# The causal pattern of the first query tile, added by VectorE instead of by an identity product on TensorE

### What does this kernel compute?

```python
gate = jnp.einsum('bnhd,bshd->bhsn', kmean, q)
...
_, idx = jax.lax.top_k(gate, min(TOPK, N))
sel = jnp.any(idx[..., None] == chunk_ids, axis=-2)
allowed = sel[:, :, :, pos // CHUNK]
causal = pos[:, None] >= pos[None, :]
mask = allowed & causal[None, None]
scale = HEAD_DIM ** (-0.5)
scores = jnp.einsum('bshd,bthd->bhst', q, k) * scale
scores = jnp.where(mask, scores, -jnp.inf)
probs = jax.nn.softmax(scores, axis=-1)
```

### Which lines change?

The two identity products of the first query tile go, one for each head. The single reduction over both heads becomes one operation a head, which adds the bf16 table to the scores in PSUM, writes the sum back in place, and takes the row minimum. The identity products of the second tile stay.

```diff
-                nc.vector.tensor_reduce(nm[q][:, 0:2], s2[:, :, 0:P], AX.X, ALU.min)
+                for h in range(2):
+                    own = s2[:, h, 0:P]
+                    nc.vector.tensor_tensor_reduce(out=own, in0=own, in1=cau_bf[:, :], scale=1.0, scalar=3.0e38,
+                                                   op0=ALU.add, op1=ALU.min, accum_out=nm[q][:, h:h + 1])
...
-                    mm(bk[:, 0:P], qt[:, q, h, 0:P], kt[:, g % 2, 0:P], start=True, stop=False)
-                    mm(bk[:, 0:P], id_bf[:, :], cau_bf[:, :], start=False, stop=True)
+                    mm(bk[:, 0:P], qt[:, q, h, 0:P], kt[:, g % 2, 0:P], start=True, stop=True)
```

### Where does the old version spend its time?

One profiled execution on the slowest core, in us unless ns is written; L12 is line 12 of the kernel. 1 busy time (PEld: TensorE's weight loads), 2 busy tenths in 40 slices (PEclk: granted clock), 3 DMA queues, 4 the chain that ended last, 5 costly groups with the idle time before them and its releaser, 6 DMA issues.

```text
span 368.8 us, 7012 instructions
## 1 busy us (share of the span) xinstructions
PE 292.1 (79%) x2030; PEld 254.0 (69%) x2031; DVE 236.3 (64%) x868; ACT 225.9 (61%) x617; POOL 187.4 (51%) x192
## 2 busy tenths in 40 slices
PE   1897899899999899999989999999885033566640
PEld 0776789798898888989888898898775023234420
DVE  3477668754557787575778756586746554187890
ACT  2687998778687878868787896878682110110000
POOL 4466676667368656466865645695700206100054
PEclk9999999999999999999999999999999656589995
DMA  7992050624000000000000000000000002400011
GB/s 252 384 307 54 2 100 16 116 32 85 0 2 3 1 2 1 0 0 0 0 0 0 0 2 1 2 2 2 0 3 1 0 0 77 157 2 1 0 43 71
DMA packets 6250, 15.85 MB, mean 43 GB/s; under 512 B 784, under 2 KB 3024, under 8 KB 6224
## 3 DMA queue, kind: packets, MB, share of 16 engines
q0 software_dynamic: 2192, 7.15, 8.4%
q1 hardware_dynamic: 3184, 7.36, 5.5%
q10 hardware_dynamic: 848, 1.03, 0.9%
HBM read 17.60 MB, written 2.13 MB: 53 GB/s over the span
## 4 chain that ended last, share of the span: by engine, by line
PE 43%; DVE 20%; ACT 16%; issue 12%; POOL 4%; DMA 3%; DVEq 2%; ACTq 0%; POOLq 0%
PE banks L960 8%; PE banks L995 7%; PE banks L977 5%; ACT pp L427 4%; PE banks L1006 3%; PE banks L966 3%; PE banks L996 3%; ACT qs L383 3%; PE banks L975 2%; ACT oT_hi L376 2%; PE banks L953 2%; DVE pp L507 2%; PE banks L986 2%; POOL scratch_rows L353 2%; ACT pp L434 2%
## 5 line engine op out<-in xcount | busy, mean ns | idle before, releaser
L276 POOL TENSOR_TENSOR qs<-qs,tab_sb 128x512 f32<-128x512 f32 (+1 forms) x48 | 53.7, 1119 | 43.4 <-ACT qs L383 43.4
L995 PE MATMUL banks<-pp,values 128*128 128x256 f32 x128 | 40.7, 400 | 7.8 <-ACT pp L427 6.4
L279 POOL TENSOR_TENSOR qs<-qs 128x512 f32<-128x512 f32 x32 | 41.6, 1300 | 9.4 <-DVE qs L507 5.2
L382 ACT ACTIVATE qs<-banks 64x512 f32<-64x512 f32 (+1 forms) x48 | 25.1, 523 | 33.6 <-PE banks L960 27.5
L977 PE MATMUL banks<-kt,qs 128*128 128x264 f32 x128 | 42.5, 414 | 0.0
L327 POOL TENSOR_TENSOR experts<-experts,tern_h 128x512 f16<-128x512 f16 (+1 forms) x32 | 39.9, 1249 | 1.8 <-DVE tern_h L617 1.8
L1006 PE MATMUL banks<-w_hi,oT_hi 128*128 128x256 f32 x128 | 38.3, 299 | 1.9 <-DVE oT_lo L507 1.9
L1006 PE MATMUL banks<-w_lo,oT_hi 128*128 128x256 f32 x128 | 35.5, 278 | 0.0
L1006 PE MATMUL banks<-w_hi,oT_lo 128*128 128x256 f32 x128 | 35.5, 277 | 0.0
L507 DVE TENSOR_TENSOR oT_lo<-banks,oT_hi 128x512 fp32r<-128x512 f32 x32 | 22.1, 692 | 15.9 <-ACT oT_hi L376 15.9
L449 ACT ACTIVATE pp<-pp,small 128x256 f32<-128x256 f32 x64 | 32.1, 502 | 0.0
(11 more groups left out here) (170 smaller groups left out, 886.7 us busy)
## 6 DMA issues: line engine op xcount, KB each, us to landing
experts<-in_masks_dram POOLq DMA_DIRECT2D x8, 512.0 KB, 6.0
experts<-in_wq_dram SPq DMA_DIRECT2D x4, 512.0 KB, 12.8
experts<-in_wo_dram SPq DMA_DIRECT2D x2, 512.0 KB, 12.5
spill<-in_wo_dram SPq DMA_DIRECT2D x2, 512.0 KB, 11.9
rows<-in_x_dram SPq DMA_DIRECT2D x1, 768.0 KB, 13.4
xscore<-scratch_rows SPq DMA_DIRECT2D x2, 264.0 KB, 3.6
xscore<-scratch_rows ACTq DMA_DIRECT2D x2, 264.0 KB, 4.0
experts<-in_wk_dram SPq DMA_DIRECT2D x1, 512.0 KB, 4.5
```

The lines of the kernel that those rows point to most:

```text
L276: nc.gpsimd.tensor_tensor(sw, sw, (sin_sb if width == 1 else sinq_sb)[:, :].unsqueeze(1).to_broadcast([P, width, S]), ALU.mult).then_inc(s ...
L279: nc.gpsimd.tensor_tensor(dst, dst, sw, ALU.add).then_inc(rotation_done, 1)
L995: mm(ot[:, h * S:(h + 1) * S], values[:, 0, g * D:(g + 1) * D], pT[:, h, 0:S], start=True, stop=False)
```

### What were the times without the change?

| | before |
|---|---|
| median of the timed runs | 370.17 us |
| the profiled execution: time, span | 370.65 us, 368.8 us |
| TensorE busy, 24 to 272 us of the span | 55.81 of 61, 58.45 of 61, 60.49 of 63, 59.09 of 63 us |
| VectorE busy, the same four stretches | 41.35, 42.09, 44.90, 42.31 us |
| ScalarE busy, the same four stretches | 51.12, 47.93, 51.11, 49.17 us |
| granted TensorE clock there | 1.00 in all four |
| identity products of the first tile (L976) | 64, with a median duration of 219 ns |

### Did it help?

Change in run time: +1.1%.

The changed kernel takes 374.21 us (median of 4 runs, 373.89 to 375.77), against 370.32 us for the kernel before on the same chip: a ratio of 1.0111, with a 95% interval of 1.0092 to 1.013. It is slower by 1.1%, where 365 us was forecast. The profiled execution took 375.77 us, its span 374.0 us.

A forecast was written before the change was run, and what follows sets the result against it. The prediction took TensorE to set the pace inside the attention loop. From 370.2 us it subtracted 6 us for the dropped products and added 1 us for VectorE, giving about 365 us, range 362.0 to 368.0.

The forecast's parts named there:

- The step that failed: Attention loop: TensorE sets the pace almost without a gap; VectorE is on the chain at the first step and in the tail.
- The products' worth: Two identity products dropped in each of 32 steps, 64 in all: 3.8 to 7.7 us, of which 6 us was taken.
- The price of a product: On TensorE's chain, each dropped identity product is worth 0.06 to 0.12 us, counting a faster product after it.
- The 80%: Share of the upper figure, 7.7 us for 64 dropped products, that the attention steps let through: 6 us.
- VectorE's price: VectorE's longer operation, behind ScalarE's copy in most steps: 1 us charged for first, last and crowded steps.
- the forecast's 0.1 to 0.25 us: Extra VectorE time in each attention step from one operation a head, estimated at 0.22 to 0.3 us a head.
- The way to the other side: VectorE's longer chain before the exponentials paces every step; 8 us outweighs 3.8 us saved: 374 us; chance of slower 0.07.

### Why was the prediction wrong?

**The step that failed: that TensorE sets the pace throughout the loop, and that VectorE stands on the chain of waits only at the first step and in the tail.** From it the prediction let about 80% of the products' time through, charged VectorE's longer operation 1 us, and had no term for VectorE being held up. The chain of the kernel before doesn't bear it out: added up from its pieces, VectorE has about 36 of the 242 us between 30 and 272 us, and 3.5 us of these in a row, from 63.07 to 66.60 us, stand where the loss arose.

**The main cause, which the prediction didn't have: in one step GpSimd holds up VectorE.** After the sixth scores of the first sequence VectorE normalises the rows of the second sequence, in two operations of the same size, and TensorE waits for them. In the kernel before the second of them ran in 0.40 us; in the changed kernel it took 2.50 us, until 0.15 us after GpSimd had issued two DMAs and done its next product. TensorE idled for 4.4 us, its granted clock fell from 1.00 to 0.50 (the lower of its two levels), and the next four groups of products took 5.59 us instead of 3.17 us. From the sixth scores to the seventh it took 13.86 us instead of 8.89 us: 4.97 us more in the profiled execution, whose span grew by 5.2 us. With these two operations alone in another form, which takes its factor from PSUM as a second tensor, the changed kernel took 370.87 us instead of 374.21 us, the clock stayed at 1.00 and that distance was 8.79 us. The same form gave the kernel before only 0.8 us (369.16 us against 369.96 us). With the identity products and the single reduction put back in the first sequence only, the kernel took 371.28 us and that distance was 8.85 us.

The Trainium skill, "SBUF — State Buffer", section "Who interferes with whom", says that VectorE and GpSimd share one pair of ports as an exclusive lock, that a VectorE operation in a two-port mode and a GpSimd one block each other whole, and that a VectorE operation with at most one SBUF input, outside those modes, doesn't contend. The trace agrees: the operation ended 0.15 us behind GpSimd's product, and with its second tensor in PSUM it took 0.48 us beside a GpSimd product that was still running. In one point the trace goes further: the page has the loser wait for the winner's instruction, and here VectorE was held through three, though its operation is recorded from 0.49 us before the second DMA issue and 1.05 us before the product. The page names `tensor_scalar`, the first form, among the operations that can run in a two-port mode; no row shows the mode.

**Either half of the change brings this on, and what tips it isn't shown.** Dropping the products and leaving VectorE as it was (the causal pattern of the first tile is then left out) gives the same 2.50 us operation, 13.52 us from the sixth scores to the seventh and 372.89 us in all. Keeping the products and adding the operation gives 2.50 us, 12.99 us and 375.91 us. So the held operation isn't the price of the new operation. Against GpSimd nothing visible moved: the pair starts 1.05 us after the start of GpSimd's product in the kernel before and 1.04 us after it in the changed one, and the second operation 0.12 us after the DMA issue in both. One thing differs in the traces: VectorE's operation before the pair took 1.71 us in the two kernels in which the second operation got through, and 1.94 to 1.95 us in the three in which it was held. No run separates this.

**The products' worth: 6 us forecast, 1.5 us measured.** That is 369.16 us against 367.66 us, the kernel before and the one that only drops the products, both with the normalisation in the form that isn't held up. The forecast took 0.12 us for each of 64 products, 0.24 us a step, and let about 80% of it through. The price of a product was right: each step that TensorE paces became 0.18 to 0.23 us shorter. The 80% failed. About half the steps of a sequence are crowded with the layer norm, the cross attention and the logits of other sequences; there the chain runs through VectorE and ScalarE too, and the time saved on TensorE ahead of them isn't gained. In the third sequence eight steps took 64.43 us before and 63.92 us with the products dropped: 0.5 us where eight times 0.22 us would be 1.8 us. Two of the eight even became longer, by 0.16 and 0.20 us; why isn't shown.

**VectorE's price: 1 us forecast, 2.2 to 3.2 us measured.** With the normalisation in the form that isn't held up, the whole change took 370.87 us and the dropped products alone 367.66 us, 3.2 us apart; the first has a spread of 3.6 us over its runs, so this is rough. Of the 3.3 us between their profiled executions, 1.7 us lie between the scores of the last two attention steps (8.86 us against 7.12 us), where TensorE's granted clock fell to 0.50 in the first and stayed at 1.00 in the second. That needs no new operation: the kernel that only drops the products, with the normalisation in its old form, showed 8.75 us there. From the first scores to the last but one the two kernels differ by 2.25 us (the first scores came 0.35 us later, and the stretch after the last scores was 1.0 us shorter). The operation itself was sized well: 0.12 us more a step on VectorE, at the low end of the forecast's 0.1 to 0.25 us (a difference that comes out with the 0.34 us from the old reduction to the next operation, and not with the reduction's 0.42 us that it names). But it is paid in the crowded steps, in which the chain runs through VectorE: with the products alone dropped the last four distances of the third sequence took 8.60, 7.33, 8.72 and 7.78 us, with the whole change 8.83, 7.47, 8.98 and 7.90 us, 0.75 us together. In the steps that TensorE paces it costs nothing (6.76 us in both).

**The way to the other side that the prediction named** had the right time, 374 us, by luck: it had VectorE's longer chain pace every step and charged 0.25 us for each of 32. The steps that TensorE paces became 0.22 us shorter instead; about 3.3 of the 3.9 us went with the one operation above.

Put together, by the medians: the other form of the normalisation takes the kernel before to 369.16 us, the dropped products to 367.66 us, VectorE's operation to 370.87 us (with the slow last step in its profiled execution), and the normalisation in its old form, held up, to 374.21 us.

### What carries over to other kernels?

A time saved on the busiest engine is worth only what the steps let through that it really paces: go through one period step by step and note which chain ends each, before multiplying. A held operation can be seen before the change: two operations of one size took 1.23 and 0.40 us, and the longer one ended just behind a product of GpSimd. Where such a pair stands on the chain of waits, a change elsewhere can make it worse, so try it in a form that isn't held up. To learn whether a small change lost by its own cost or by such a hold-up, run each half of it alone: here both halves lost, which no sum of their own costs explains.

### What did the runs show of the hardware?

- A VectorE operation that takes 0.40 us was held for 2.50 us, through two DMA issues of GpSimd (1.17 us) and the product behind them (1.30 us), so the loss is longer than any one operation on the other side. With its second tensor in PSUM the same work took 0.48 us beside a running product of GpSimd.
- A wait of TensorE of 4.4 us cost 2.4 us more after it was over, by the lower clock; a wait of 1.64 us at the same place cost nothing of the kind.
- Three of the variants showed 8.75 to 8.86 us between the scores of the last two attention steps instead of 6.90 us, with TensorE's granted clock at 0.50 there: the whole change with the normalisation in the other form (370.87 us), the change without the first sequence (371.28 us) and the dropped products alone (372.89 us). What brings it about wasn't tried, and part of their time may lie in it.
